# A new order of work for an audio tower, and ScalarE issuing two thirds of the Q and K placement transfers

**Profile.** How to read it: one execution, slowest core, us unless ns; L and a number is a source line. 1 busy time by engine, 2 the same in 40 slices (tenths; PEclk the granted TensorE clock), 3 DMA queues, 4 the chain that set the end, 5 groups by cost and what they waited for, 6 DMA issues and landing times. The chain is left out here.

```text
span 3870.0 us, 62217 instructions
## 1 busy us (share of the span) xinstructions
PE 3602.0 (93%) x22896; PEld 2616.9 (68%) x22896; DVE 2173.9 (56%) x5467; ACT 1585.2 (41%) x3268; POOL 242.5 (6%) x459
## 2 busy tenths in 40 slices
PE   5799999999999999999999999999999999999987
PEld 4566677766677766667766667766667776666654
DVE  2366665556665556655555665555666555565442
ACT  0244443444443444433444443444444344443333
POOL 0000000000000000000000000000000000000000
PEclk8799999999899989989998998999899999898876
DMA  2323333232334232333332333333233333133320
GB/s 84 48 52 65 55 75 75 59 66 52 51 75 76 60 70 52 62 60 75 61 74 47 61 61 75 64 70 64 51 54 75 76 60 75 46 60 63 74 57 27
DMA packets 209859, 243.09 MB, mean 63 GB/s; under 512 B 23234, under 2 KB 191766, under 8 KB 209176
## 3 DMA queue, kind: packets, MB, share of 16 engines
q1 hardware_dynamic: 209560, 239.12, 31.9%
HBM read 78.94 MB, written 8.26 MB: 23 GB/s over the span
## 5 line engine op out<-in xcount | busy, mean ns | idle before, releaser
L1105 DVE TENSOR_REDUCE row_max<-score 126x2 f32<-126x504 f32 x1536 | 1010.3, 680 | 385.2 <-PE score L687 366.6
L896 ACT ACTIVATE room<-prob 126x504 f32<-126x504 f32 x1536 | 855.5, 594 | 481.1 <-PE prob L711 460.3
L711 PE MATMUL prob<-qT,kT 50*126 50x252 f32 x3072 | 651.2, 337 | 96.9 <-ACT room L896 72.8
L687 PE MATMUL score<-kT,qT 48*126 48x252 f32 x3072 | 630.9, 332 | 30.4 <-DMA qT<-q_lo 18.4
L711 PEld LDWEIGHTS prob<-qT,kT 50*126 50x126 f32 x3072 | 417.2, 196 | 318.9 <-ACT room L896 204.7
L687 PEld LDWEIGHTS score<-kT,qT 48*126 48x126 f32 x3072 | 406.6, 196 | 271.2 <-issue 125.8
L726 PE MATMUL front<-room,vaug 126*32 126x252 f32 x5120 | 370.2, 410 | 1.0 <-ACT room L896 0.7
L1091 DVE SCALAR_TENSOR_TENSOR k_lo<-front,qk_bias,k_hi 128x252 fp32r<-128x252 f32 x128 | 55.5, 476 | 349.8 <-ACT k_hi L865 184.5
L616 PE MATMUL back<-values,gelT 128*126 128x256 f32 x1024 | 236.4, 379 | 0.0
L726 PEld LDWEIGHTS front<-room,vaug 126*32 126x32 f32 x5120 | 141.6, 114 | 113.5 <-issue 31.6
L616 PEld LDWEIGHTS back<-values,gelT 128*126 128x126 f32 x1024 | 190.1, 188 | 26.3
(11 more groups left out here) (176 smaller groups left out, 4901.9 us busy)
## 6 DMA issues: line engine op xcount, KB each, us to landing
experts<-in_fw SPq DMA_DIRECT2D x128, 512.0 KB, 5.1
kT<-k_hi SPq DMA_DIRECT2D x384, 126.0 KB, 3.9
qT<-q_hi SPq DMA_DIRECT2D x384, 126.0 KB, 4.3
kT<-k_lo SPq DMA_DIRECT2D x192, 126.0 KB, 4.1
qT<-q_lo SPq DMA_DIRECT2D x192, 126.0 KB, 4.5
out<-hf SPq DMA_DIRECT2D x32, 252.0 KB
xs<-in_x SPq DMA_DIRECT2D x32, 128.0 KB, 2.2
qT<-maxT SPq DMA_DIRECT2D x192, 15.8 KB
```

The source lines that it names most:

```text
L687: last = pe.matmul(score_bank[n % 2][0:TT, tt * TP:(tt + 1) * TP], qT[i][r:r + CORE, p, tt * TT:(tt + 1) * TT], kT[i][r:r + CORE, p, :], s ...
L711: last = pe.matmul(prob_bank[n % 2][0:TT, tt * TP:(tt + 1) * TP], kT[i][r:r + CORE + 2, p, tt * TT:(tt + 1) * TT], qT[i][r:r + CORE + 2, p ...
L896: act.activation(probs[:, n % RING, :, :], prob_bank[n % 2][0:TT, 0:2 * TP].rearrange("p (k t) -> p k t", k=2), ACT.Exp, scale=SCALE[st]). ...
L1105: dve.tensor_reduce(row_max[SET_N[c, st] % 2][:, :, h], score_bank[n % 2][0:TT, 0:2 * TP] .rearrange("p (t k) -> p t k", t=2), AX.X, ALU.m ...
```

**Old kernel.**

| | before |
|---|---|
| median of 3 runs | 3867.89 us (3867.34 to 3880.07) |
| the profiled execution, its own time | 3871.8 us |
| its span | 3870.0 us |
| granted TensorE clock, mean | 0.946 |
| TensorE matmul, busy | 3602.0 us (93%), 22896 instructions |
| TensorE weight load, busy | 2616.9 us (68%) |
| VectorE, busy | 2173.9 us (56%), 5467 instructions |
| ScalarE, busy | 1585.2 us (41%), 3268 instructions |
| GpSimd, busy | 242.5 us (6%) |
| DMA queue of the kernel | 31.9% of 16 engines' span |

**Computes.**

```python
h = _L0_tok_ref(x, W, b, ...)                      # window of 5 frames, relu, batch norm
h = h + _L0_attn_ref(_layernorm(h), key_tokens, value_tokens)
h = h + _L0_ffn_ref(_layernorm(h), w_route, compress, routed)
# set 0: 16 heads of 16
q = (x @ Wq.T).reshape(B, S, H, Hd)                # k and v likewise
energy = jnp.einsum('bqhd,bkhd->bhqk', q, k)
attn = jax.nn.softmax(energy / jnp.sqrt(D), axis=-1)
out = jnp.einsum('bhqk,bkhd->bqhd', attn, v)
# sets 1 and 2: the same with biases, projected by mha_wo, mixed by mha_probs; then
top 2 of 8 experts: gelu(n2 @ fw1[e]) @ fw2[e], weighted
```

**Change tried.** Two things change. First, the plan: PERIOD and all places are new, so that the stages of neighbouring clips interleave in another order on every engine, and FRONT assigns the products to the two pools anew. Sorted with PERIOD 1147, `score` and `attend` stages that follow each other on TensorE have heads of opposite parity more often (one head even, the other odd). Second, a placement of Q or K is six transfers: four of the high part and two of the low part. Before, SyncE issued all six after the low part was written. Now ScalarE issues the four of the high part straight after the stage that writes it (`high`), waiting for that write and for the table to be free, and SyncE issues the two of the low part. The number of transfers and their bytes stay the same.

Of the plan only some stretches are shown, of before (-) and of after (+).

```diff
-PERIOD = 1416
+PERIOD = 1147
 PLAN = """
...
-    score.0.9@3637 score_out.0.14@3638 score_out.0.15@3638 place_max.0@3643 max_split.0@3646 score.0.10@3668
-    score.0.11@3678 score.0.12@3683 max_columns_out.0@3715 score.0.13@3717 score.0.14@3718 score.0.15@3752
-    attend_out.0.0@3753 attend_out.0.1@3755 place_k.1@3764 attend_out.0.2@3765 attend_out.0.3@3766
-    attend_out.0.4@3767 attend_out.0.5@3776 attend_out.0.6@3786 attend_out.0.7@3786 attend_out.0.8@3786
-    attend_out.0.9@3787 weigh_out.0.0@3787 max_columns.0@3795 attend_out.0.10@3814 weigh_out.0.1@3823
-    attend.0.0@3826 attend.0.1@3827 attend.0.2@3828 attend.0.3@3843 attend_out.0.11@3844 attend.0.4@3855
-    attend_out.0.12@3866 attend_out.0.13@3867 attend_out.0.14@3875 attend_out.0.15@3879 weigh_out.0.2@3882
-    attend.0.5@3897 attend.0.6@3909 weigh.0.0@3918 attend.0.7@3921 weigh_out.0.3@3928 attend.0.8@3937
...
-    score_out.2.3@4629 score.1.12@4632 attend_out.1.2@4647 score_out.2.4@4675 score.1.13@4677 attend_out.1.3@4686
-    attend_out.1.4@4690 score.1.14@4698 score.1.15@4706 score_out.2.5@4706 score.2.0@4709 score_out.2.6@4714
-    score.2.1@4715 score_out.2.7@4715 attend_out.1.5@4719 attend_out.1.6@4719 score.2.2@4738 max_columns.1@4740
-    score.2.3@4741 score_out.2.8@4755 score_out.2.9@4760 attend.1.0@4765 score.2.4@4765 score.2.5@4766
-    attend_out.1.7@4774 attend.1.1@4775 attend_out.1.8@4775 score_out.2.10@4776 attend.1.2@4777 attend_out.1.9@4777
-    score_out.2.11@4777 score_out.2.12@4780 logits_exp.0@4787 score.2.6@4788 attend.1.3@4789 score.2.7@4790
-    attend.1.4@4795 attend.1.5@4799 score.2.8@4800 score.2.9@4800 attend.1.6@4806 attend.1.7@4807 weigh.1.0@4807
-    attend.1.8@4809 score.2.10@4809 score_out.2.13@4809 attend_out.1.10@4814 attend.1.9@4826 weigh_out.1.0@4839
-    weigh_out.1.1@4840 score.2.11@4847 score_out.2.14@4847 score_out.2.15@4847 max_split.2@4848 attend.1.10@4851
-    attend_out.1.11@4851 attend_out.1.12@4853 attend.1.11@4854 score.2.12@4854 mix_weights@4856 place_max.2@4861
...
+    place_q.0@2643 score.0.0@2648 score.0.1@2661 v.0.0@2670 v.0.1@2672 score.0.2@2684 score.0.3@2689 score.0.4@2690
+    score.0.5@2707 score_out.0.0@2707 score_out.0.1@2719 score_out.0.2@2721 score_out.0.3@2727 score.0.6@2728
+    score_out.0.4@2728 score_out.0.5@2728 score_out.0.6@2728 score_out.0.7@2728 score_out.0.8@2728 score.0.7@2736
+    score_out.0.9@2737 score.0.8@2741 score_out.0.10@2742 score_out.0.11@2750 score_out.0.12@2751 v_out.0@2754
+    score.0.9@2761 score.0.10@2762 score_out.0.13@2764 score_out.0.14@2764 score_out.0.15@2768 score.0.11@2778
+    score.0.12@2786 max_split.0@2790 score.0.13@2802 score.0.14@2804 score.0.15@2811 max_columns_out.0@2816
+    attend_out.0.0@2861 max_columns.0@2862 attend_out.0.1@2863 attend_out.0.2@2878 attend.0.0@2904
+    attend_out.0.3@2905 attend.0.1@2906 attend.0.2@2907 attend.0.3@2908 attend_out.0.4@2908 attend_out.0.5@2917
+    attend.0.4@2922 attend_out.0.6@2922 attend.0.5@2929 weigh.0.0@2930 attend.0.6@2931 attend_out.0.7@2932
+    attend_out.0.8@2932 attend_out.0.9@2933 attend_out.0.10@2937 attend.0.7@2938 attend.0.8@2943 weigh_out.0.0@2954
+    attend_out.0.11@2959 attend_out.0.12@2961 attend_out.0.13@2964 weigh_out.0.1@2966 attend.0.9@2968 weigh.0.1@2968
+    attend.0.10@2973 attend.0.11@2973 place_max.0@2983 attend_out.0.14@2990 attend_out.0.15@2994 attend.0.12@2998
+    attend.0.13@2999 attend.0.14@3001 weigh_out.0.2@3005 attend.0.15@3011 weigh.0.2@3011 weigh.0.3@3013
...
+    max_columns_out.1@3585 score.2.1@3592 score.2.2@3604 max_columns.1@3613 max_split.1@3621 attend_out.1.0@3623
+    attend_out.1.1@3629 attend.1.0@3635 score.2.3@3636 attend.1.1@3657 score.2.4@3670 v.2.0@3670 score.2.5@3671
+    attend.1.2@3674 attend_out.1.2@3677 score_out.2.1@3678 score.2.6@3684 score.2.7@3687 score_out.2.2@3694
+    attend_out.1.3@3695 score_out.2.3@3695 attend.1.3@3696 score_out.2.4@3696 score.2.8@3699 score_out.2.5@3699
+    score_out.2.6@3700 score_out.2.7@3701 v.2.1@3703 attend_out.1.4@3704 attend_out.1.5@3707 attend_out.1.6@3710
+    score.2.9@3710 score.2.10@3711 attend.1.4@3725 attend.1.5@3726 weigh.1.0@3728 score_out.2.8@3732 attend.1.6@3733
+    attend.1.7@3733 attend_out.1.7@3733 score_out.2.9@3733 score_out.2.10@3733 score.2.11@3736 attend_out.1.8@3737
+    score.2.12@3746 attend.1.8@3747 attend_out.1.9@3747 attend.1.9@3752 weigh.1.1@3753 mix_weights@3754
+    attend.1.10@3755 bias_rows@3756 place_max.1@3757 score.2.13@3757 score.2.14@3764 attend.1.11@3774
+    score.2.15@3778 score_out.2.11@3779 attend.1.12@3781 weigh.1.2@3781 attend.1.13@3783 score_out.2.12@3784
...
 """
...
@@ -137,9 +137,8 @@
     return short[name] + text if name in short else None
 
 
-FRONT = {"a0", "a2", "c11", "c21", "ffn", "gz", "h10", "h11", "k0", "k1", "k2", "lg0", "mx0", "mx1", "mx2", "n1T",
-         "n2T", "n4T", "o00", "o01", "o02", "o03", "o10", "o11", "o12", "o13", "o21", "o23", "q0", "q1",
-         "rc", "wo1", "y1"}
+FRONT = {"a2", "a3", "c00", "c01", "c10", "c11", "c21", "cegT", "conv", "ffn", "h01", "h10", "k0", "k1", "lg1",
+         "n1T", "n2T", "o00", "o02", "o10", "o12", "o13", "o22", "o23", "q1", "q2", "rc", "wo0", "wo1", "y1"}
 POOLS = ([], [])
 for clip_, name_, args_ in SEQUENCE:
     fill_ = fill_of(name_, args_)
@@ -343,6 +342,16 @@
 
             return SET_N[key] // TABLES + 1
 
+        def place_parts(eng, c, st, w, slots):
+
+            i = table_of((c, st))
+            table = {"q": qT, "k": kT}[w][i]
+            parts = {"q": (hi["q"], hi["q"], lo["q"]), "k": (hi["k"], lo["k"], hi["k"])}[w]
+            for s in slots:
+                for j in range(2):
+                    eng.dma_start(table[HW * j + s:HW * j + s + CORE:SLOTS, :, :].bitcast(F32),
+                                  parts[s][:, j, :].bitcast(F32)).then_inc(placed[w][i], 16)
+
         eye = oT[:, 0, 0:128]
         key_rows = room[:, 0:NK * D].rearrange("p (k d) -> p k d", k=NK)
         heads_w = [experts[st // 2][:, (st % 2) * DK * 2 * D:(st % 2 + 1) * DK * 2 * D].rearrange("p (k f) -> p k f", k=DK)
@@ -472,23 +481,18 @@
                     sp.dma_start(xs[:, :, :], inp["x"][c, :, :].rearrange("(t p) d -> p t d", p=128))\
                       .then_inc(x_loaded, 16)
 
-                def place(c, st, w, table, parts):
-
-                    i = table_of((c, st))
-                    last = set_before(SETS_RUN, SET_N, (c, st), TABLES)
-                    if last is not None:
-                        sp.wait_ge(shifted_full, max(NTH["attend"][last + (h,)] for h in range(H)))
+                def place_low(c, st, w):
+                    before = set_before(SETS_RUN, SET_N, (c, st), TABLES)
+                    if before is not None:
+                        sp.wait_ge(shifted_full, max(NTH["attend"][before + (h,)] for h in range(H)))
                     wait_read(sp, c, f"{w}{st}")
-                    for j in range(2):
-                        for s, part in enumerate(parts):
-                            sp.dma_start(table[i][HW * j + s:HW * j + s + CORE:SLOTS, :, :].bitcast(F32),
-                                         part[:, j, :].bitcast(F32)).then_inc(placed[w][i], 16)
+                    place_parts(sp, c, st, w, {"q": (2,), "k": (1,)}[w])
 
                 def place_q(c, st):
-                    place(c, st, "q", qT, (hi["q"], hi["q"], lo["q"]))
+                    place_low(c, st, "q")
 
                 def place_k(c, st):
-                    place(c, st, "k", kT, (hi["k"], lo["k"], hi["k"]))
+                    place_low(c, st, "k")
 
                 def place_max(c, st):
                     i = table_of((c, st))
@@ -865,6 +869,11 @@
                             ins = act.activation(hi[w][:, j, :], ps[:, j * TP:(j + 1) * TP], ACT.Identity,
                                                  bias=qk_bias[:, st - 1, "qk".index(w), j:j + 1])
                     ins.then_inc(hi_ready[w], 1)
+                    act.wait_ge(hi_ready[w], NTH["hi" + w][c, st])
+                    before = set_before(SETS_RUN, SET_N, (c, st), TABLES)
+                    if before is not None:
+                        act.wait_ge(shifted_full, max(NTH["attend"][before + (h,)] for h in range(H)))
+                    place_parts(act, c, st, w, {"q": (0, 1), "k": (0, 2)}[w])
 
                 def hiq(c, st):
                     high(c, st, "q")
```

More of the change, by code:

```diff
@@ new lines @@
+    x_load@0 x_columns_out@1235 x_columns@1260 conv.0@1271 conv.1@1272 batch_norm@1338 norm_token.1@1356
+    rows_token.1@1411 n1@1548 n1_out@1616 gram_out@1707 gram@1727 diagonals@1820 spread_out@1839 spread@1848
+    keys.0@1894 keys.1@1910 keys.2@1954 keys_out.0@1956 keys_out.1@1967 keys.3@1968 keys_out.2@1968
+    token_values.0.0@1981 keys_out.3@1989 token_values.0.1@2008 token_values_out@2072 norm_token.2@2083
+    rows_token.2@2084 token_values.1.0@2085 token_values.1.1@2092 route_out@2133 n2_out@2163 n2@2166 route@2196
@@ new lines @@
```

(33 more changed lines are left out.)

**After the run.** New time over old: 0.9675, so faster.

The changed kernel takes 3746.32 us, median of 4 runs (3738.33 to 3753.19), against 3869.77 us before: ratio 0.9675, 95% interval 0.9649 to 0.9702, so 3.25% faster, by about 123 us. The prediction was 3758 us.

What follows compares the result with a forecast made beforehand. The prediction took TensorE to bound the kernel and summed 3868 us, less 155 us for more head pairs, plus 45 us for denser bursts and ScalarE's issues, to 3758 us, 8 times in 10 between 3665 and 3860.

Steps and rivals of the forecast that it cites:

- TensorE bounds the kernel: Whole kernel: TensorE is busy for 93% of the span, VectorE next with 56%, so shortening TensorE's sequence shortens the end.
- The gross gain of 155 us: On TensorE: 512 more pairs of neighbouring heads of opposite parity, at an estimated 0.3 us each, save 155 us.
- The count of pairs made by hand: In the two plans' steady order: disjoint opposite-parity pairs rise from about 31 to about 47 of 48 possible a clip.
- The 45 us for denser bursts and ScalarE's issues: Cost against the gain: longer waits for banks and ScalarE's 24 transfers a clip, 1 to 2 us a clip on both.
- the earlier start of the high parts: At Q's placement: the earlier start can save only part of 18.4 us of TensorE's waits.
- an issue between exponentials stalls the shifted scores behind it: On ScalarE: 24 transfers a clip at 0.60 us, 14 us of a clip's 121, can stall the scores.
- The other side as the prediction put it: TensorE stands still in about half of ScalarE's 14 us a clip; 224 us return, about 3935 us; slower had chance 0.12.

**Why the prediction was right in its time, and where its sum was off.**

**The main cause.** The new order sets heads of opposite parity side by side on TensorE. A head uses rows 0 to 47 or 64 to 111 of the array, and two such heads run at the same time: a head alone holds TensorE for 0.423 us (median), a pair of opposite parity for 0.432 us, two of the same parity for about 0.66 us. The steady order has some 47 disjoint pairs a clip instead of 32. In the changed kernel with nothing but the names of heads exchanged, so that 33 pairs were left, the time was 3895.46 us, 149 us above the changed kernel's 3746.32 us and 0.6% above the kernel before; with 16 pairs it was 4213.49 us. So with 33 pairs instead of 47 the changed kernel has no gain left. Of these 149 us an estimate of 103 us is TensorE's rows (448 pairs at 0.66 - 0.43 = 0.23 us) and the rest a worse clock, of which more below. How much of the order's own 192 us, named below, is not pairs was not run by itself. One part that exchanging names can't show is that heads stand alone less often: 558 single heads in the kernel before, 31 in the changed one. Two that stand apart take 2 x 0.423 us and two of the same parity side by side 0.66 us, so that 527 single heads fewer are worth about 527 / 2 x 0.19 = 50 us even without regard to parity (an estimate).

This agrees with what the Trainium skill, TensorEngine Tiling (Array Packing), says under Key Properties, that different tiles can load weights and multiply in parallel. The same page of the Trainium skill gives, under Theoretical Speedup, a factor of up to 2 for a dimension of at most 64; here 2 heads with a contraction of 48 or 50 take 0.432 us against 2 x 0.423, nearly that factor.

**That TensorE bounds the kernel** was right: with the same 22896 matmuls its busy time fell by 91 us and the span by 119 us.

**The gross gain of 155 us**, from 16 more pairs a clip at 0.3 us each, was under-sized. The order alone, with SyncE issuing all transfers, gained 192 us (3873.53 to 3681.53). The count of pairs made by hand (31 to 47) was within one a clip. Their price was put at 0.3 us each; exchanging names took away 14 pairs a clip, 448 in all, and cost 149 us, 0.33 us each, and 31 a clip, 992 in all, cost 467 us, 0.47 us each. Only some 0.23 us of that is TensorE's rows (0.66 - 0.43). The other part is a term that the prediction lacked, the granted clock: the run with 33 pairs spent 160 us more at half clock than the changed kernel, that with 16 pairs 700 us more. What a microsecond at half clock loses can be read in the changed kernel, where the same 280 matmuls of a clip, from just before the rounding of Q of set 0 on, took 33.2 us in 13 clips at full clock and 39.6 us in 16 clips with 17.1 us at half clock (medians): 6.4 / 17.1 = 0.37 us. With it the clock makes 59 and 259 us (estimates), and with 103 and 228 us of rows the sums are 162 and 487 us against 149 and 467 us measured.

**The 45 us for denser bursts and ScalarE's issues** were near in net and wrong in kind. The bursts' part is already inside the 192 us: with the order alone TensorE waited 102.3 us for exponentials and row maxima together, before 81.2 us. Letting ScalarE issue moved the time from 0.9507 to 0.9675 of the kernel before, about 65 us. That net is two effects of opposite sign. With only Q of set 0 left to SyncE the ratio is 0.9312: the other five placements from ScalarE gain 0.0195 (75 us). The prediction had said that the earlier start of the high parts could save only part of 18.4 us of waits; in the new order these waits are longer. With SyncE alone TensorE waited 28 times, 43.8 us, for Q's placement, with Q of set 0 alone on SyncE twice, 13.3 us. How the rest of the 75 us comes about isn't shown. And Q of set 0 costs 0.0363 (140 us). The prediction named the mechanism, an issue between exponentials stalls the shifted scores behind it, and the trace of the changed kernel shows it, on ScalarE and then on TensorE:

```profile
1433.46 2.52 ACTq L352 DMA_DIRECT2D qT<-q_hi  x4
1436.03 1.07 ACT L905 ACTIVATE room<-prob 126x504 f32<-126x504 f32 x2 [2.60 <-issue]
```

```profile
1436.67 0.71 PE L715 MATMUL prob<-qT,kT 50*126 50x252 f32 x2 [0.32 <-ACT room L905]
```

But the stall itself is small, 0.3 us in most clips and 1.2 us at most: TensorE's wait for exponentials is 64.4 us in the changed kernel and 48.4 us with Q of set 0 on SyncE. Most of the cost comes behind it, as stretches that start at the same point of the work show (us, busy of PE, PEld, DVE, ACT, POOL, granted clock, DMA); first a clip of the changed kernel, then a later clip of it, then a clip with Q of set 0 on SyncE:

```profile
1433.60:1437.00 3.40, 3.08 (x16) 2.13 (x15) 3.40 (x8) 0.97 (x2) 0.00 (x0) 0.97 0.90 188
1437.00:1454.10 17.10, 16.47 (x98) 10.09 (x97) 8.08 (x17) 7.64 (x17) 0.00 (x0) 0.51 0.14 24
```

```profile
1659.60:1663.00 3.40, 3.08 (x16) 2.03 (x14) 3.40 (x8) 1.01 (x2) 0.00 (x0) 1.00 0.87 191
1663.00:1680.10 17.10, 15.16 (x154) 9.85 (x152) 12.87 (x25) 11.61 (x25) 0.00 (x0) 1.00 0.14 25
```

```profile
1608.70:1612.10 3.40, 3.40 (x30) 2.36 (x33) 3.40 (x8) 1.30 (x3) 0.00 (x0) 1.00 0.25 69
1612.10:1629.20 17.10, 15.43 (x162) 9.92 (x154) 13.86 (x26) 12.18 (x26) 0.00 (x0) 1.00 0.19 50
```

In the first TensorE gets through 98 matmuls in 17.1 us at half clock, in the other two through 154 and 162. Such a drop of some 17 us follows here in 16 of 30 clips of the changed kernel and in 1 of 30 with Q of set 0 on SyncE; over the whole run that is 540 us at half clock against 298. The cost closes on this one stretch of 280 matmuls: 15 drops more at 6.4 us are 96 us, and without a drop the stretch takes 33.2 us against 32.2, 30 us in 30 clips, so 126 us, against the 121 us by which the spans of the two profiled runs differ (3751.4 and 3630.0).

The Trainium skill, TensorE: Matmul & The Clock Gate, Part 1, lists the same two states of the clock, 1.2 and 2.4 GHz; the traces here show only 0.5 and 1.0.

**The two errors had opposite signs**, 37 us too little gain and 20 us too little cost, and so the time came out 12 us from the forecast (17 us, less 5 us by which the kernel before ran slower beside these runs than the 3868 us of the sum). That closeness is luck: the clock, which made some 40 and 55% of what the two exchanges of names cost and most of what ScalarE's issues cost, isn't in the sum at all.

**The other side as the prediction put it**, TensorE standing still while ScalarE issues, 3935 us, didn't come with the new order. It came, and worse, with the old one: the same issues on ScalarE under the old order took 4317.24 us. There K's and Q's issues of set 0 stand one behind the other ahead of exponentials and TensorE waits 4.8 us for them in each of 31 clips, 148 us in all, and K's issues of set 2 stand ahead of the experts' gelu, for which it waits 72.2 us instead of 32.6; the time at half clock rose by 730 us. Whether ScalarE may issue a transfer depends on what the order puts behind it.

**What stays open.** Moving the high part of Q of set 0 alone to ScalarE, all else on SyncE, cost nothing by the ratios (0.9503 against 0.9507), though in the changed kernel the same four issues cost 140 us. In the traces the exponential behind these issues had its input ready for 0.99 us in that run and 1.96 us in the changed kernel; that K's issues just ahead of Q's make the difference is read from this and was not tested by itself. Nor is it shown what brings the clock down. The same stall of 0.32 us was followed by a drop in one of the clips shown above and by none in the other; and with only Q of set 0 on ScalarE the drop came in 13 of 30 clips without a wait of TensorE for an exponential there of 0.15 us or more, with SyncE alone in 5 of 30 (in the fastest of its executions). What the runs show is that who issues the high part of Q of set 0, beside ScalarE's other five placements, decides how often the drop comes, 16 times or once.

**What to carry to other kernels.**

Where matmuls use less than half of the array's rows, put two with disjoint rows next to each other in TensorE's program: here the second was free, and exchanging names in a fixed order, with 16 pairs a clip left of 47, was enough to lose 12%. Even two with the same rows are better off side by side (0.66 us against 2 x 0.423). Before a transfer is issued from a compute engine, look at what stands behind it there; four issues are 2.5 us of that engine's time, at times up to 4.0 us, though no busy column shows them. Look at the granted clock behind a change and not only at the waits: with 16 us more of waits for exponentials came some 240 us more at half clock, and each of these cost 0.37 us.

**What was not expected of the hardware.**

- The clock made more of the differences than the waits did: behind 3.4 us in which TensorE was busy for 3.08 us the clock fell to half for 17 us in one clip and stayed full in another of the same kernel, and the six runs range from 298 to 1241 us at half clock.
- A microsecond at half clock cost 0.37 us over the same 280 matmuls, and 0.45 us in `weigh` alone (1.91 us instead of 1.06).
- At full clock, two heads of the same parity side by side (0.66 us) are cheaper than two that stand apart (2 x 0.423 us); with 0.432 us for opposite parity there are three prices for the same four matmuls.
- The same four issues in a row, the high part of Q of set 0, took ScalarE from 2.51 to 3.43 us in the changed kernel's 32 clips, with a median of 2.53 us.
